# Layer 0's f1 rows to all partitions: by DMA through DRAM in place of GpSimd's broadcast

## The edit

The f1 rows of a graph are written from SBUF to a DRAM tensor by one DMA (`f1row`), and each head's row is read back into all partitions by a DMA with a partition stride of zero (`bcast`). Both are issued by SyncE, which now runs an ORDER of its own with the adjacency loads, stores and loads of x in it. `rows` is two matmuls (one per half of the nodes) with the eight f1 columns of `WX0` as the stationary, written to 8 partitions, and two drains. The lists of the other engines are reordered too.

```diff
-EARLY = dict(... gen_full=27, gen_free=27, ... bcast=8, ...)
+EARLY = dict(... gen_full=25, gen_free=25, ... even_land=64, odd_land=64, rowland=16, ...)
 pe="""
-A mask 0, A mask 1, A mask 2, L tp 2, A mask 3, L proj 2, L bc 2, L rows 2, L mean 2, A mask 4, L wt 2 0,
+A mask 0, A mask 1, L tp 2, A mask 2, L proj 2, L bc 2, L rows 2, A mask 3, L mean 2, A mask 4, L wt 2 0,
...
 dve="""
-A cut2 0, L ln 2 0, L ln 2 1, L lin 2, A sel 0, A sel 1, L rows 2, L rng 2, L arg 2, L val 2, L wt 2 0,
-L wt 2 1, L wt 2 2, L wt 2 3, A val 0 1, A cut1 1, A cut2 1, L post2 2 0, L post2 2 1, L post3 2 0,
+A cut2 0, L ln 2 0, L ln 2 1, L lin 2, A sel 0, A val 0 1, L rows 2, L rng 2, L arg 2, L val 2, L wt 2 0,
+A cut1 1, L wt 2 1, A cut2 1, L wt 2 2, L wt 2 3, A sel 1, L post2 2 0, L post2 2 1, L post3 2 0,
 L post3 2 1, L ln 3 0, L ln 3 1, L lin 3, A sel 2, A sel 3, A sel 4, L rng 3, L arg 3, L val 3, L wt 3 0,
...
 pool="""
-A sel 0, A sel 1, L rng 2, A sel 2, A sel 3, A sel 4, L rng 3, A sel 5, A sel 6, C a8 0, A rng 1, C a8 1,
-C a8 2, C a8 3, C a8 4, C a8 5, A sel 7, C rng 0, C a8 6, C a8 7
+L rng 2, L rng 3, C a8 0, C a8 1, C a8 2, A rng 1, C rng 0, C a8 3, C a8 4, C a8 5, C a8 6, C a8 7
+""",
+    sp="""
+C adj 0, C adj 1, A bcast 2, C adj 2, A bcast 3, C adj 3, C adj 4, C adj 5, A bcast 4, A bcast 5,
+A bcast 6, C adj 6, A bcast 7, C adj 7, L store, C x_in, L gt, C f1row, C bcast 0, C bcast 1
...
+            def f1row(g):
+                wait(early, g, "gen_free", USE[0]["rows"] + 2)
+                alone()
+                sp.dma_start(rows_dram[g.par], early.rows[0:H, 0, :])\
+                    .then_inc(early.S["rowland"], 16)
+
+            def bcast(g, h):
+                if h == 0:
+                    wait(early, g, "rowland", 16)
+                    alone()
+                    wait(early, g, "f2_range", 1)
+                if h >= 2:
+                    wait(early, g, "mplus", 2 * (h - 1))
+                alone()
+                sp.dma_start(early.Fb[:, h % 2, :], rows_dram[g.par, h:h + 1, :].to_broadcast([P, N]))\
+                    .then_inc(early.S[BCAST[h % 2]], 16)
...
-            def broadcast(g, h):
-                wait(early, g, "gen_free", USE[0]["rows"] + 2 * (h // 4) + 2)
-                if h >= 2:
-                    wait(early, g, "mplus", 2 * (h - 1))
-                alone()
-                q = 32 * (h % 4)
-                nc.gpsimd.partition_broadcast(early.Fb[:, h % 2, :], early.rows[q:q + 1, h // 4, :])\
-                    .then_inc(early.S["bcast"], 1)
-                wait(early, g, "bcast", h + 1)
...
             def rows(g, layer):
-                    for r in range(2):
-                        for f in range(2):
-                            drain(g, 0, "rows", 2 * r + f, early.rows[:, r, f * HALF:(f + 1) * HALF], HALF)
+                    for f in range(2):
+                        drain(g, 0, "rows", f, early.rows[0:H, 0, f * HALF:(f + 1) * HALF], HALF)
...
             def sel(g, h):
-                wait(early, g, "bcast", h + 1)
+                wait(early, g, BCAST[h % 2], 16 * (h // 2 + 1))
...
             def rows(g, layer):
-                    for r in range(2):
-                        for f in range(2):
-                            o = bank(g, 0, "rows", 2 * r + f)
-                            last = nc.tensor.matmul(o, WR0[:, r, :], early.hT[:, f * HALF:(f + 1) * HALF],
-                                                    start=True, stop=True)
-                            full(last, 0)
+                    for f in range(2):
+                        o = bank(g, 0, "rows", f)
+                        last = nc.tensor.matmul(o[0:H, :], WX0[:, HD:HD + H], early.hT[:, f * HALF:(f + 1) * HALF],
+                                                start=True, stop=True)
+                        full(last, 0)
```

More of the change, by code:

```diff
@@ L23 @@
 RING = 4
-SETUP = 30
+SETUP = 27
 LOADS = 16
-EARLY = dict(ln_var=1, ln_log=1, rstd=1, nmr=1, h_ready=2, res_h=1, gen_full=27, gen_free=27, mean_lhs=2, f2_range=2,
-             f2_gmax=2, args=2, exps=3, v_ready=4, bcast=8, act_cmp=8, mplus=16,
+EARLY = dict(ln_var=1, ln_log=1, rstd=1, nmr=1, h_ready=2, res_h=1, gen_full=25, gen_free=25, mean_lhs=2, f2_range=2,
+             f2_gmax=2, args=2, exps=3, v_ready=4, even_land=64, odd_land=64, rowland=16, act_cmp=8, mplus=16,
              slot_full=26, act_slot=26, weights=8, tile_done=7, mneg=4, eexp=4, xc_ready=2)
@@ L55 @@
     pe="""
-A mask 0, A mask 1, A mask 2, L tp 2, A mask 3, L proj 2, L bc 2, L rows 2, L mean 2, A mask 4, L wt 2 0,
+A mask 0, A mask 1, L tp 2, A mask 2, L proj 2, L bc 2, L rows 2, A mask 3, L mean 2, A mask 4, L wt 2 0,
 L wt 2 1, L wt 2 2, L wt 2 3, A mask 5, A mask 6, A mask 7, A head 0 0, A head 0 1, A head 1 0,
 A head 1 1, A head 2 0, L tp 3, A head 2 1, L proj 3, A head 3 0, L bc 3, A head 3 1, A head 4 0,
-A head 4 1, L wt 3 0, L wt 3 1, L wt 3 2, L wt 3 3, A head 5 0, A head 5 1, A head 6 0, A head 6 1,
+L wt 3 0, A head 4 1, L wt 3 1, L wt 3 2, L wt 3 3, A head 5 0, A head 5 1, A head 6 0, A head 6 1,
@@ L60 @@
 L tp 4, L gproj, A head 7 0, A head 7 1, L gagg 0, L gagg 1, L gagg 2, A tp 1 0, L gagg 3, L gagg 4,
-L gagg 5, L gagg 6, L gagg 7, A tp 1 1, A proj 1, A bc 1, L gstat, A rows 1, L gq, L gout, C tr 0,
-A mean 1, A wt 1 0, C tr 1, A wt 1 1, C tr 2, A wt 1 2, A wt 1 3, C tr 3, C tp 0, C tr 4, C proj 0,
-C rows 0, C tr 5, C mean 0, C tr 6, C tr 7
+L gagg 5, L gagg 6, L gagg 7, A tp 1 1, A proj 1, A bc 1, L gstat, A rows 1, L gq, L gout, A mean 1,
+C tr 0, A wt 1 0, A wt 1 1, A wt 1 2, C tr 1, A wt 1 3, C tp 0, C tr 2, C proj 0, C tr 3, C tr 4,
@@ L64 @@
+C rows 0, C tr 5, C tr 6, C mean 0, C tr 7
 """,
     act="""
[L66 to L75, removed]
@@ L76 @@
-C tr 4, C rows 0, C arg 0, C tr 5, C mean 0, C tr 6, C tr 7
+L ln 2 0, A sel 0, L ln 2 1, A mask 0, L lin 2, A mask 1, C conv 0, L tp 2, C conv 1, L proj 2, L rows 2,
+A mask 2, L arg 2, A sel 1, L mean 2, C conv 2, A mask 3, A mask 4, L out1 2, A mask 5, A mask 6,
+L post3 2 0, L post3 2 1, L ln 3 0, A mask 7, A head 0 0, L ln 3 1, C conv 3, A head 0 1, A sel 2,
+A head 1 0, L lin 3, A head 1 1, A sel 3, L tp 3, A head 2 0, A sel 4, L proj 3, A head 2 1, L arg 3,
+A head 3 0, C conv 4, A head 3 1, A sel 5, A head 4 0, A sel 6, C conv 5, A head 4 1, L out1 3,
@@ new lines @@
+A head 5 0, C conv 6, A head 5 1, L post3 3 0, L post3 3 1, L ln 4 0, L ln 4 1, A head 6 0, A sel 7,
+L lin 4, L tp 4, A head 6 1, C conv 7, L gproj, L gcut1 0, A comb3 0, L gcut2 0, A head 7 0, A head 7 1,
+L gagg 0, L gagg 1, L gagg 2, L gagg 3, A tp 1 0, L gagg 4, L gagg 5, A comb3 1, L gagg 6, L gagg 7,
+A tp 1 1, A proj 1, A rows 1, L gcut1 1, L gcut2 1, C ln 0 0, L gstat, C ln 0 1, A arg 1, L gq, L gout,
+C tr 0, A mean 1, C lin 0, C tr 1, A out1 1, C tp 0, C tr 2, C proj 0, A post3 1 0, C tr 3, A post3 1 1,
@@ L77 @@
+C tr 4, C rows 0, C arg 0, C tr 5, C tr 6, C mean 0, C tr 7
 """,
     dve="""
-A cut2 0, L ln 2 0, L ln 2 1, L lin 2, A sel 0, A sel 1, L rows 2, L rng 2, L arg 2, L val 2, L wt 2 0,
-L wt 2 1, L wt 2 2, L wt 2 3, A val 0 1, A cut1 1, A cut2 1, L post2 2 0, L post2 2 1, L post3 2 0,
+A cut2 0, L ln 2 0, L ln 2 1, L lin 2, A sel 0, A val 0 1, L rows 2, L rng 2, L arg 2, L val 2, L wt 2 0,
+A cut1 1, L wt 2 1, A cut2 1, L wt 2 2, L wt 2 3, A sel 1, L post2 2 0, L post2 2 1, L post3 2 0,
 L post3 2 1, L ln 3 0, L ln 3 1, L lin 3, A sel 2, A sel 3, A sel 4, L rng 3, L arg 3, L val 3, L wt 3 0,
@@ L83 @@
 L ln 4 0, L ln 4 1, A comb1 0, L lin 4, A sel 7, A comb2 0, L gcut1 0, A comb3 0, L gcut2 0, A comb1 1,
-A comb2 1, A comb3 1, L greg, C ln 0 0, L gcut1 1, A rows 1, C ln 0 1, L gcut2 1, C lin 0, A rng 1,
-A arg 1, A val 1, A wt 1 0, A wt 1 1, A wt 1 2, A wt 1 3, L gend, A post2 1 0, A post2 1 1, C rows 0,
+A comb2 1, A comb3 1, L greg, A rows 1, L gcut1 1, C ln 0 0, C ln 0 1, A rng 1, L gcut2 1, A arg 1,
+A val 1, A wt 1 0, C lin 0, A wt 1 1, A wt 1 2, A wt 1 3, L gend, A post2 1 0, A post2 1 1, C rows 0,
 C rng 0, A post3 1 0, C arg 0, A post3 1 1, C val 0 0, C cut1 0, C degrees
@@ L139, in adjacency_gnn_stack @@
         WX0 = sb("WX0", [P, C0], F32)
-        WR0 = sb("WR0", [P, 2, P], F32)
         WX1 = sb("WX1", [P, 2, E1 + 1], F32)
@@ L174, in adjacency_gnn_stack @@
         gt_dram = nc.dram_tensor("gt_dram", (P, B * N), F32).ap()
+        rows_dram = nc.dram_tensor("rows_dram", (2, H, N), F32).ap()
         def stream(name, per, heads, gen_banks):
@@ L307, in adjacency_gnn_stack @@
         ring4 = [early.mps[:, 0, :], early.mps[:, 1, :], late.gen[:, 1, :], late.gen[:, 2, :]]
-        USE = {0: dict(T=0, proj=2, rows=10, mean=14), 1: dict(T=15, proj=19, bc=23, mean=25, agg=26),
+        USE = {0: dict(T=0, proj=2, rows=10, mean=12), 1: dict(T=13, proj=17, bc=21, mean=23, agg=24),
                2: dict(T=0, proj=2, bc=5, mean=7, agg=8), 3: dict(T=11, proj=13, bc=16, agg=18),
@@ L324, in adjacency_gnn_stack @@
         L1_SLOT = 3 * NT
+        BCAST = ("even_land", "odd_land")
```

(52 more changed lines are left out.)

## What the kernel has to compute

```python
h = jnp.maximum(_layernorm(x, axis=-1), 0.0)
h = jnp.einsum('bnf,hfd->bhnd', x, W1)             # H = 8 heads, D = 32
f1 = jnp.einsum('bhnd,hd->bhn', h, a1[:, :D])
f2 = jnp.einsum('bhnd,hd->bhn', h, a1[:, D:])
e = jax.nn.leaky_relu(f1[..., :, None] + f2[..., None, :], ALPHA)
e = jnp.where(mask[:, None, :, :], e, NEG)
att = jax.nn.softmax(e, axis=-1)
hp = jax.nn.elu(jnp.einsum('bhij,bhjd->bhid', att, h))
...                                                # a second attention, then layers 1, 2 and 3
```

## Baseline

| what | value |
|---|---|
| runs | 1845.35, 1847.47, 1840.95 us |
| profiled execution, its own time | 1845.32 us |
| its span, first to last instruction | 1843.2 us |
| mean granted TensorE clock | 0.914 of full speed (the page's PEclk row) |
| TensorE busy | 1544.6 us (84%) |
| VectorE busy | 1425.9 us (77%) |
| ScalarE busy | 855.7 us (46%) |
| GpSimd busy | 205.5 us (11%) |
| DMA, share of 16 engines | 10.1% (the kernel's own queue) |
| chain that ended last | PE 54%, DVE 29%, issue 11%, ACT 4%, DMA 1% |
| GpSimd's broadcasts (L475) | 64, busy 101.0 us |

### Profiler output for the unedited kernel

How to read it: one execution, slowest core, us unless ns; L and a number is a source line. 1 busy time by engine, 2 the same in 40 slices (tenths; PEclk the granted TensorE clock), 3 DMA queues, 4 the chain that set the end, 5 groups by cost and what they waited for, 6 DMA issues and landing times.

```text
span 1843.2 us, 51839 instructions
## 1 busy us (share of the span) xinstructions
PE 1544.6 (84%) x21620; PEld 1317.4 (71%) x21620; DVE 1425.9 (77%) x2535; ACT 855.7 (46%) x1756; POOL 205.5 (11%) x171
## 2 busy tenths in 40 slices
PE   1695699897989699897989699897989799865587
PEld 1495589875987589875987589875987589755553
DVE  3777799968998699868897699869897789845424
ACT  4452635446444535545554536545544525512214
POOL 1210201011001101011002101011102101000000
PEclk9897899998999899998999899998999899987777
DMA  5010000110010110110010010110010000004003
GB/s 164 24 40 24 10 29 33 37 35 24 26 48 2 36 45 17 37 35 24 26 48 11 27 47 15 37 35 24 26 48 13 1 2 3 2 27 134 1 4 91
DMA packets 45776, 60.40 MB, mean 33 GB/s; under 512 B 4577, under 2 KB 34529, under 8 KB 45537
## 3 DMA queue, kind: packets, MB, share of 16 engines
q1 hardware_dynamic: 45536, 56.98, 10.1%
HBM read 45.81 MB, written 11.01 MB: 31 GB/s over the span
## 4 chain that ended last, share of the span: by engine, by line
PE 54%; DVE 29%; issue 11%; ACT 4%; DMA 1%; SPq 0%; POOL 0%; DVEq 0%; POOLq 0%; ACTq 0%
PE early_mps L1197 10%; PE early_mps L1214 10%; PE late_gen L1249 7%; PE early_mps L1249 5%; DVE early_m L918 5%; PE late_gen L1307 5%; PE early_gen L1161 4%; DVE late_ring L937 3%; DVE early_m L925 2%; PE late_gen L1285 2%; PE late_gen L1161 2%; PE early_gen L1249 2%; DVE xres L1011 2%; PE late_gen L1274 1%; DVE early_hn L946 1%
## 5 line engine op out<-in xcount | busy, mean ns | idle before, releaser
L1214 PE MATMUL early_mps<-early_vf,early_m 128*128 128x66 bf16 x12288 | 409.0, 196 | 37.1 <-ACT early_vf L626 27.4
L1214 PEld LDWEIGHTS early_mps<-early_vf,early_m 128*128 128x128 fp8e4 x12288 | 405.6, 98 | 43.9 <-issue 43.0
L1197 PE MATMUL early_mps<-early_vf,ADJ 128*128 128x264 bf16 x1536 | 213.2, 301 | 70.8 <-DVE early_vf L907 66.0
L918 DVE TENSOR_SCALAR early_m<-early_fb,early_nf 128x1024 fp8e4<-128x1024 f32 x320 | 244.2, 828 | 28.8 <-PE early_mps L1214 26.7
L1197 PEld LDWEIGHTS early_mps<-early_vf,ADJ 128*128 128x128 fp8e4 x1536 | 155.1, 102 | 124.3 <-issue 75.2
L1249 PE MATMUL late_gen<-late_hn,late_ring 128*128 128x129 f32 x2048 | 234.3, 277 | 5.2 <-DVE late_ring L937 4.7
L1249 PEld LDWEIGHTS late_gen<-late_hn,late_ring 128*128 128x128 f32 x2048 | 231.5, 193 | 8.2 <-issue 6.0
L612 ACT ACTIVATE early_m<-early_fb,early_bigf 128x1024 uint8<-128x1024 f32 x192 | 205.4, 1140 | 20.4 <-PE early_mps L1214 12.9
L475 POOL PARTITION_BROADCAST early_fb<-early_rows x64 | 101.0, 1579 | 595.5 <-DVE early_m L925 581.7
L937 DVE SCALAR_TENSOR_TENSOR late_ring<-late_ht,late_fac,ADJ 128x1024 f32<-128x1024 f32 x128 | 162.2, 1325 | 5.3 <-PE late_gen L1249 4.6
L925 DVE TENSOR_TENSOR early_m<-early_m,ADJ 128x1024 uint32<-128x1024 uint32 x128 | 151.1, 1223 | 2.7
(11 more groups left out here) (239 smaller groups left out, 2210.6 us busy)
## 6 DMA issues: line engine op xcount, KB each, us to landing
adj_in<-in_adj SPq DMA_DIRECT2D x64, 512.0 KB, 3.7
xres<-in_x SPq DMA_DIRECT2D x8, 512.0 KB, 4.2
gt_dram<-late_hn SPq DMA_DIRECT2D x7, 512.0 KB, 2.7
early_vf<-gt_dram SPq DMA_DIRECT2D x14, 256.0 KB, 5.2
x_dram<-xres SPq DMA_DIRECT2D x6, 512.0 KB, 4.9
ADJ<-x_dram SPq DMA_DIRECT2D x6, 512.0 KB, 7.8
out<-ADJ SPq DMA_DIRECT2D x12, 256.0 KB, 3.5
out<-xres SPq DMA_DIRECT2D x4, 256.0 KB, 3.7
```

The source lines that it names most:

```text
L918: go(nc.vector.tensor_scalar(early.M[:, h % 2, t, :], early.Fb[:, h % 2, :], early.nf2[:, k:k + 1], None, ALU.is_ge, saturate=False))
L1197: last = nc.tensor.matmul(early.mps[:, i % 2, 0:H * E], AT[:, g.par, j, i * P:(i + 1) * P], V0[q][:, j, :, E:2 * E], start=(j == 0 and q = ...
L1214: last = nc.tensor.matmul(early.mps[:, k % 2, i * 2 * E:(i + 1) * 2 * E], early.M[:, h % 2, j, (HT * f + i) * P:(HT * f + i + 1) * P], V0[ ...
```

## Timing with the edit

Run time went down by 0.61%.

The changed kernel took 1830.44 us (median of five runs, 1829.6 to 1831.97) against 1847.47 us for the kernel before, run beside it (median of five, 1840.95 to 1848.55). The ratio is 0.9939 with a 95% interval of 0.9919 to 0.9959: faster by 8 to 15 us, under 1%, where 38 us were forecast. The two medians alone would say 17 us, but the kernel before varies by more than the changed one: 23 later runs of it had medians of 1842.4 and 1840.9 us, which fit the ratio.

A forecast was written before the change was run, and what follows sets the result against it. TensorE and VectorE were taken to bound the kernel alternately, each counting only where waited for. VectorE's 3 us plus TensorE's 1.7 to 2 us made about 4.7 us a graph, 38 us over 8 graphs: 1808 us, range 1784 to 1838.

The forecast's parts named there:

- the new order: Reordered engine lists: may fill a little of TensorE's 23 us idle per step or cost as much; counted as nothing.
- The mechanism: VectorE slows beside each of GpSimd's eight broadcasts, about 1.0 us each, roughly 8 us of VectorE per graph.
- VectorE term: Removing GpSimd's broadcasts: some three of eight per graph lie where VectorE leads, so about 3 us a graph gained.
- TensorE term: Halving the f1 matmuls saves 1.7 to 2 us of TensorE a graph, where it and ScalarE's drains lead.
- The rival: At consecutive head compares, row transfers queue behind adjacency loads, landing 2 to 3 us late: about 1870 us; slower, chance 0.08.

## Looking back

### Why the prediction was wrong

The prediction gave 1808 us, 38 us under before: about 3 us of VectorE and 1.7 to 2 us of TensorE for each of 8 graphs, and nothing for the new order of the lists. The kernel took 1830.44 us. That lies inside the stated range of 1784 to 1838 us, but the gain is 8 to 15 us, less than half of the forecast.

**The main cause: GpSimd's casts moved into the place of its broadcasts.** The step that failed is "The new order may fill a little of TensorE's 23 us of idle time per step, or cost as much; I count nothing for it". The new GpSimd list holds five of a graph's eight casts to fp8 behind the layer-0 range reduction, beside the stretch of VectorE from the range reduction to the layer-0 values, for which TensorE waits 7.5 to 10.7 us in each step; the old list holds two there. With GpSimd's list alone put back, the changed kernel took 1813.3 us instead of 1830.4 us (ratios to before 0.9838 and 0.9939), and the stretch was 12.6 us instead of 14.9. That is 17 us; the forecast was off by 22. The prediction looked at the new order only for TensorE's idle time and did not ask what GpSimd would now run beside VectorE, though it had just priced the same contention for the broadcasts.

**The mechanism was right.** A GpSimd instruction slows VectorE beside it: five compares took 3.40 us alone and 4.45 us with one broadcast. With the DMA and all the old lists of the four compute engines the kernel took 1814.8 us, 26 us under before by the ratio of 0.9859. With the eight broadcasts of a graph put back there, into a buffer that nobody reads, it took 1841.3 us, as much as before (0.9998). So what the DMA saves is contention, not the wait for a row to arrive. Nor is it a hold-up in GpSimd's list: VectorE's waits for GpSimd's maxima add up to 20.2, 20.9 and 20.3 us in these three kernels. The Trainium skill says in "SBUF — State Buffer", section "Who interferes with whom", that VectorE and GpSimd share one pair of ports as an exclusive lock: where VectorE's instruction is in a two-port mode, or reads two inputs from SBUF while GpSimd's reads SBUF, one of the two blocks for a whole instruction, while TensorE and ScalarE never wait. The traces agree: one cast of 1.0 to 1.1 us adds 0.6 to 0.9 us to a VectorE instruction of 0.2 us, and ScalarE's compares take 1140 ns before and 1141 ns after.

**The size of the VectorE term was right for the loop.** "About 3 us" a graph were forecast as lying on the path, three broadcasts of eight. With the old lists a loop step fell from 205.9 to 202.9 us, by 3.0 us. About 2.0 us of them lie in the stretch between range and values (14.66 to 12.64 us), where two broadcasts had run; the place of the other 1.0 us was not isolated, and since three of eight was a guess, its fit is in part luck. In the kernel as changed a step was 206.3 us, and none of it was left.

**The TensorE term was worth nothing.** "half is 1.7 to 2 us of TensorE, at a place where it and ScalarE's drains lead" is the second step that failed. The busy time was sized about rightly, 4.0 us before and 1.9 us after. But some 10 us behind the f1 matmuls TensorE waits 7.5 us or more for VectorE's values, so it has time to spare. With each f1 matmul run twice, 1.7 us more a graph, the kernel took 1832.2 us, with 1830.4 us for the change, where the term asked for 14 us more. So 14 to 16 us of the forecast did not come. (Whether ScalarE's two drains, which were not put back with them, are worth anything is not shown.)

**The sum as the runs have it.** All of the relief, with the old lists, is 26 us, where the VectorE term alone said 24. The casts take 17 us back, which leaves 9 us, inside the 8 to 15 us measured. The other new lists come out even: with only GpSimd's old list in the changed kernel it took 1813.3 us, with all the old lists 1814.8 us; the new ones start the loop 5.6 us earlier and cost 1.2 us in each of six steps.

**What was won lies outside the loop.** The first mask matmul of graph 1, from which the loop's steps are measured, comes 10.7 us earlier, and the six steps behind it take 2.8 us more. With the old lists and the DMA it came 5.4 us earlier, and with the new lists and the old broadcast 5.9 us; the two nearly add up. A further 5.7 us of the difference of the two profiled spans lie in the last graph's code, which both kernels share: 9 us of it ran at a granted clock of 0.50 before and 0.83 after. The kernel before with only its lists changed ran that code as fast as the changed kernel, so it is not counted as a gain of the change; that rests on one profiled execution of each.

**The rival did not happen.** It had row transfers landing 2 to 3 us late behind adjacency loads, for 1870 us. A row transfer landed 4.0 us after issue (3.4 to 6.5), a head's compare and AND take 5.8 us, and no wait of an engine in the two loop steps from 600 to 1010 us names a DMA. In the whole trace none names a row transfer.

### What to carry to other kernels

When two engines slow each other, price every instruction of the one that can run beside the critical stretch of the other, and look again after each reordering: a slot freed by one is taken by the next in its list. Before counting saved busy time, look for the next long wait of that engine; what lies just ahead of it may be free already. And when the steady part of a pipelined kernel should gain, measure one step of it, since the end-to-end time mixes it with the fill and with the clock of the drain.

### What the runs showed of the hardware that was not expected

GpSimd's cost to VectorE hardly depends on the length of VectorE's instruction. A cast of 1.04 us took a VectorE instruction of 128x64 elements from 0.19 to 1.04 us (L872), and one of 128x512 from 0.69 to 1.44 us (L1010). With all casts moved away the stretch took 11.1 us in place of 14.9 with five, 0.76 us a cast. In the kernel with the unused broadcasts put back, two casts came to stand beside VectorE instructions of 2.3 us or more, and there the casts themselves took 2.75 and 2.87 us. So a list of tiny instructions on VectorE is held up by each of the back-to-back casts, and beside long ones fewer casts run.

About the same waits brought the low clock to different work. In the changed kernel TensorE waits 2.84, 0.68 and 0.85 us around the layer-3 transposes; its 16 float32 matmuls of 128x128 behind them took 3.77 us at a granted clock of 0.52, where the kernel before runs them in 2.05 us at 1.00. Before, the slow ones were 96 mask matmuls ahead of them, 5.44 us at 0.50 behind a wait of 3.81 us, where 192 of the same kind take 6.14 us at 1.00. So 1.7 us were lost in one and 2.4 us in the other, at another place. The changed kernel's stretch of 16 matmuls, then the 96 and the 16 of the kernel before (the clock is the figure behind the five busy times):

```profile
749.20:753.00 3.80, 3.79 (x22) 3.73 (x23) 3.59 (x9) 1.80 (x4) 0.00 (x0) 0.52 0.40 120
```
```profile
751.40:756.70 5.30, 5.25 (x97) 5.28 (x97) 4.94 (x10) 3.19 (x8) 0.00 (x0) 0.50 0.01 3
758.70:760.80 2.10, 2.02 (x21) 2.01 (x22) 2.03 (x4) 0.84 (x2) 0.00 (x0) 1.00 0.67 202
```
